# The 16-head attention stages: the row maxima go out and come back ahead of the splits of keys and queries on GpSimd

## What was changed

In the loop over groups, GpSimd's `bounce_out` comes first, ahead of the splits of the keys and (in D, in g = 0) the normaliser `rstd_of`. `bounce_in` comes ahead of the splits of the queries. The order of the splits among themselves stays, and so do the programs of the other engines.

```diff
         for G in range(GROUPS):
             b, g = divmod(G, NG)
+            if G + 1 < GROUPS:
+                bounce_out(G + 1)
             if g == 0 and b and b + 1 < NB:
                 split("k", b + 1, 0)
             if g == 1 and b + 1 < NB:
                 split("k", b + 1, 1)
             if layer1 and g == 0 and b + 2 < NB:
                 rstd_of(b + 2)
-            if G + 1 < GROUPS:
-                bounce_out(G + 1)
-            if g == 0 and b + 1 < NB:
-                split("q", b + 1, 1)
             if g == 1 and not layer1 and b + 2 < NB:
                 rstd_of(b + 2)
             if layer1 and g == 3 and b:
                 second_stage(b - 1)
+            if G + 1 < GROUPS:
+                bounce_in(G + 1)
+            if g == 0 and b + 1 < NB:
+                split("q", b + 1, 1)
             if g == 3 and b + 2 < NB:
                 split("q", b + 2, 0)
-            if G + 1 < GROUPS:
-                bounce_in(G + 1)
```

## The computation

```python
# A: layer 0, per batch, q from layernorm(x), k and v from the context
qp, kp, vp = relu(q @ Wq.T), relu(k @ Wk.T), relu(v @ Wv.T)
E = NORM * einsum('bqhd,bkhd->bhqk', qh, kh)
out = einsum('bhqk,bkhd->bqhd', softmax(E), vh)
x = x + tanh(g) * out
# D: layer 1, on layernorm(x), with rotary positions, biases and a causal mask
scores = where(causal, einsum('bqhd,bkhd->bhqk', q, k) * scale, -inf)
ctx = einsum('bhqk,bkhd->bqhd', softmax(scores), v)
x1 = layer_norm(x + ctx @ Wo.T + bo)
```

## The kernel as it stood

| | |
|---|---|
| time, median of 3 runs | 1933.54 us (1928.89 to 1936.39) |
| the profiled execution's own time / its span | 1945.46 / 1943.7 us |
| mean granted TensorE clock | 0.936 of full speed |
| busy share PE / DVE / ACT / POOL | 91% / 67% / 43% / 39% |
| chain that ended last, by engine | PE 67%, DVE 11%, DMA 9%, issue 5%, ACT 4%, POOL 3% |
| chain: DMA A_QS<-A_scratch_m / A_scratch_m<-A_MT / D_QS<-D_scratch_m | 3% / 2% / 1% |
| copies of A_QS<-A_scratch_q / A_KS<-A_scratch_k, issue to landing (median) | 3.8 / 6.8 us |

### One profiled run, no edit

One profiled execution on the slowest core, in us unless ns is written; L12 is line 12 of the kernel. 1 busy time (PEld: TensorE's weight loads), 2 busy tenths in 40 slices (PEclk: granted clock), 3 DMA queues, 4 the chain that ended last, 5 costly groups with the idle time before them and its releaser, 6 DMA issues.

```text
span 1943.7 us, 31507 instructions
## 1 busy us (share of the span) xinstructions
PE 1762.3 (91%) x10372; PEld 1110.8 (57%) x10372; DVE 1307.7 (67%) x3520; ACT 838.4 (43%) x1713; POOL 752.6 (39%) x960
## 2 busy tenths in 40 slices
PE   3899999999889999999987889899999997899996
PEld 2233333333248888888776767454555554577785
DVE  2777777776835555556677777767776778567775
ACT  1376666766742222222233343554554555512120
POOL 2222232232213333334424342445454642246566
PEclk8698999999779999999998999989998998899998
DMA  6533553346110000000020127443244433020000
GB/s 149 129 73 84 132 133 100 78 97 149 46 37 1 1 0 0 0 1 1 17 67 28 55 85 127 89 111 74 62 101 101 101 90 86 3 95 20 17 20 25
DMA packets 91343, 125.46 MB, mean 65 GB/s; under 512 B 13736, under 2 KB 45888, under 8 KB 91200
## 3 DMA queue, kind: packets, MB, share of 16 engines
q1 hardware_dynamic: 85056, 121.54, 26.4%
q0 software_dynamic: 6144, 2.12, 0.6%
HBM read 80.55 MB, written 42.99 MB: 64 GB/s over the span
## 4 chain that ended last, share of the span: by engine, by line
PE 67%; DVE 11%; DMA 9%; issue 5%; ACT 4%; POOL 3%; SPq 1%; DVEq 0%; POOLq 0%; ACTq 0%
PE banks L111 32%; PE banks L473 8%; PE banks L437 6%; PE banks L449 6%; PE banks L516 5%; PE banks L507 4%; DMA A_QS<-A_scratch_m 3%; ACT A_PT L820 2%; DMA A_scratch_m<-A_MT 2%; DVE banks L651 1%; PE banks L492 1%; DMA D_QS<-D_scratch_m 1%; PE banks L457 1%; PE banks L550 1%; DVE banks L1880 1%
## 5 line engine op out<-in xcount | busy, mean ns | idle before, releaser
L655 DVE TENSOR_REDUCE A_nm<-banks 128x2 f32<-128x1024 f32 x256 | 310.4, 1224 | 143.4 <-PE banks L437 143.2
L820 ACT ACTIVATE A_PT<-banks 128x512 f32<-128x512 f32 x512 | 277.9, 595 | 165.4 <-PE banks L449 162.4
L651 DVE CUSTOM_DVE_ANT_0 banks<-banks,D_mask_s 128x128 f32<-128x128 f32 (+3 forms) x512 | 238.5, 517 | 83.7 <-PE banks L437 82.9
L820 ACT ACTIVATE D_PT<-banks 128x512 f32<-128x512 f32 (+1 forms) x384 | 181.1, 524 | 208.3 <-PE banks L457 207.8
L111 PE MATMUL banks<-B_w_hi,B_x_hi 128*128 128x512 f32 x512 | 205.8, 402 | 1.4 <-DVE A_o_tmp L684 1.4
L111 PE MATMUL banks<-B_w_lo,B_x_hi 128*128 128x512 f32 x512 | 204.1, 399 | 0.0
L111 PE MATMUL banks<-B_w_hi,B_x_lo 128*128 128x512 f32 x512 | 204.0, 398 | 0.0
L1476 DVE SCALAR_TENSOR_TENSOR all_X<-banks,B_gates,all_X 128x256 f32 (+1 forms) x160 | 77.0, 482 | 143.8 <-PE banks L111 142.8
L437 PEld LDWEIGHTS banks<-A_KS,A_QS 48*128 48x128 f32 x512 | 51.2, 196 | 197.3 <-issue 151.6
L1628 POOL TENSOR_TENSOR B_acc_b<-B_acc_b,B_scaled 128x256 f32<-128x256 f32 x160 | 118.5, 740 | 117.0 <-ACT B_scaled L1571 109.2
L437 PE MATMUL banks<-A_KS,A_QS 48*128 48x512 f32 x512 | 134.8, 524 | 25.2 <-DMA A_KS<-A_scratch_k 21.1
(11 more groups left out here) (305 smaller groups left out, 3859.3 us busy)
## 6 DMA issues: line engine op xcount, KB each, us to landing
A_QS<-A_scratch_q SPq DMA_DIRECT2D x32, 256.0 KB, 3.8
A_KS<-A_scratch_k SPq DMA_DIRECT2D x32, 256.0 KB, 6.8
D_QS<-D_scratch_q SPq DMA_DIRECT2D x32, 256.0 KB, 4.0
D_KS<-D_scratch_k SPq DMA_DIRECT2D x32, 256.0 KB, 7.0
all_X<-in_x_dram SPq DMA_DIRECT2D x8, 512.0 KB, 8.1
A_c_t<-in_ctxT_dram SPq DMA_DIRECT2D x8, 512.0 KB, 9.3
A_scratch_q<-A_q_hi SPq DMA_DIRECT2D x16, 256.0 KB
A_scratch_q<-A_q_lo SPq DMA_DIRECT2D x16, 256.0 KB
```

The lines of the kernel that those rows point to most:

```text
L651: made = dve.tensor_tensor_reduce(s_ps[:, buffer(i), e, 0:n], s_ps[:, buffer(i), e, 0:n], mask_s[:, S - n:S], -1.0, BIG, ALU.add, ALU.min, ...
L655: dve.tensor_reduce(nm[:, G % 2, :].rearrange("p (e u) -> p e u", e=2)[:, :, u], s_ps[:, i % 2, :, 0:n], axis=AX.X, op=ALU.max, negate=Tru ...
L820: act.activation(PT[:, 2 * u + e, 0:n], ring[:, bank_of[key], 0:n], ACT.Exp, scale=DH ** -0.5).then_inc(act_took, 1)
```

## Forecast, written ahead of the run

The prediction took TensorE to set the pace in the 16-head stages. Late x in A cost 25 us, other waits gave back some 2.5 in A and 7 in D: +15 on 1933.5, forecast 1948 us, range 1927 to 1960.

## Measured

New time over old: 1.0098, so slower.

The changed kernel took 1953.1 us (median of 12 runs), the kernel before 1933.74 us (12 runs): 1.0098 times as long, 95% interval 1.0074 to 1.0123. It is slower by 1%.

The account below looks back on a forecast made before the run.

Parts of the forecast that it names:

- x would go out some 11.5 us after the send and land in 7.7: Stage A, g = 0: copy of x, issued at 266.6 us before, goes out about 275.7 and lands 7.7 us later, at 283.4.
- VectorE would stand some 7 us: Stage A: VectorE wants x at 276.5 us, but it lands at 283.4, so VectorE stands some 7 us.
- this happens in five batches: Stage A: the loss holds for batches 1 to 5, with both a moved split and an x to load: +25 us.
- stage A would lose 25 us from x and get back 2.5: Stage A: the late x costs 25 us over five batches; the two other waits give back some 2.5 us.
- The scores behind the wait were to begin 5 us later: Stage A: scores of step 3 move from 281.5 to about 286.5 us; TensorE loses 5 us net of the removed wait.
- the causal stage (D) would give back 7 us: Stage D: some 7 us of 10.4 us of waits for the maxima go; no x is loaded, the split hardly moves.
- the predicted +15: Whole kernel: the sum of the terms in A and D, +15 us on 1933.5 us.
- the return of the maxima in A was held by two things: End of g = 0: the return waits behind the queries' split and shares queues with stacked-half loads; A's waits total 10.1 us.
- The strongest way to the other side: Stage A: x lands in time, only waits of 10.1 + 10.4 us go, about 1914 us; chance of over 0.5% faster 0.11.

## Afterwards

### Why the prediction was right, and where its sizes were off

The main cause: in stage A the changed order delays the copy of x, and TensorE stands for it indirectly. The keys of the next batch were split in a gap in which GpSimd waited for the maxima anyway; put behind the send of the maxima, the split starts some 9 us later. SyncE issues in program order the store of these keys, the load of the stacked half, and then x of the batch after. VectorE stood 43.3 us for x in five waits, where it had not stood at all, and TensorE 41.9 us until VectorE had taken the maxima of earlier scores (4.0 before). With x issued ahead of the late keys and all else as changed, the kernel took 1912.42 us, beside 1941.64 us for the kernel before in the same session: slower turned into 1.5% faster. With the moved split of the keys alone in the kernel before, it took 1964.42 us.

Point by point:

- That x would go out some 11.5 us after the send and land in 7.7: measured 12.0 and 8.1 us. That VectorE would stand some 7 us: 7.77 in the batch read. That this happens in five batches: five waits. Right.
- That stage A would lose 25 us from x and get back 2.5, some 22 in all: it lost 31.3 us (479.4 to 510.7), and against the same order with x moved forward 38.4. The mechanism was right, the loss of one batch too small. The scores behind the wait were to begin 5 us later, and nothing was added for the clock; counted from the send they began 5.8 us later, and in the stretch that followed at a granted clock of 0.50 the next two scores lost 2.1 us more. From send to send of the first group this batch took 68.1 us, where it took 60.5 before: 8 us.
- That the causal stage (D) would give back 7 us, since its waits for the maxima were 10.4: it gave back 23.6 (476.8 to 453.2), and with the change in that stage alone the kernel gained 23.7 us. This is the term that was wrong most: it counted the waits and put the clock behind them at nothing. Each of the three waits over 1 us (1.98, 3.09 and 3.64) was followed by a stretch at a clock of 0.50, and its batch took some 65 us, where batches of the changed kernel without one took 56 to 57. The waits were the smaller part of what they cost.
- The two errors have opposite signs: A lost 9 us more than predicted, and D gained 17 us more. In the traces the two stages come to +7.7 us, about half of the predicted +15, while the medians of the kernel came to +19.4. The direction rested on the right cause; that the size came so close is partly luck.
- That the return of the maxima in A was held by two things, the queries' split on GpSimd ahead of it and the load of the stacked half on the same queues: by the runs it was mostly the second. With the queries behind the return but the keys ahead of the send, A took 481.0 us, as before (479.4), and 7.3 of the 10.1 us of waits for the maxima stayed; with the keys moved and the queries not, the wait fell from 10.1 to 2.4 us. The keys ahead of the send start the load, and the copy of x behind it, just when the maxima travel. The one move that cleared the way for the maxima is the one that held up x.

The strongest way to the other side, that x lands in time after all, did not come about: it took 8.1 us with the earlier collision gone. When x was moved forward, the time was 1912.42 us, about the 1914 that was given for that way; but the gain was 29 us on the 1941.64 measured beside it, where the 1914 stood for a gain of 20 on 1933.5, so the two agree in part by chance.

What stays open: the sum of the stages in the two traces (+31.3 and -23.6) is below the difference of the medians; the traced execution of before was 11.7 us above its median, and which stages of its other executions were shorter no trace shows. The runs with one part of the change have the same gap: the keys' move alone cost 22.8 us (9 to 33 by the 95% interval) and the change in D alone gained 23.7 (11 to 36), together about nothing, where the whole change cost 19.4 against runs of before whose median was 7.9 us lower. So the signs of the two parts are shown, and their sizes only within these intervals. In D several moves were made at once, and no run tells which of them took the waits away.

### What to carry to other kernels

When work is moved behind a transfer, follow what its end releases, down the in-order queue, and look for a transfer that waits behind it for another reason: here a copy of x that no line of the diff names. A gap in which an engine waits is a cheap place for such work, but look at what the work sets off there: here the early split held up nothing on GpSimd, yet the load that it released met the maxima on the queues. Price a wait of TensorE by the stretch behind it too: look at the granted clock there before taking the wait's own length as its cost.

### What the runs showed of the hardware that was not expected

A wait of 2.0 to 3.6 us on TensorE took some 9 us from a batch of D, since the granted clock went from 1.00 to 0.50 and stayed there for some 12 us of mostly busy work. And a send of the maxima, 16 KB, for which GpSimd stood 1.4 us in the changed kernel in groups without a load beside it (g = 2 and g = 3), held it for 4.64 us when the load of the stacked half ran beside it, in the kernel with the keys ahead of the send.
